# Scoring four quads of heads at once, a front ordered by arrivals, and the Silu table for three tiles, in a transformer block on eight cores

## What was changed

All four quads of a group are scored in one step, in four banks and four row groups of TensorE, so a group has one step in place of two and the banks are not alternated: a bank's next mask waits for its own exponential, and the scores wait for all four masks. At the front, the sines and the first tile's work stand ahead of the later units' in the streams, the copy of the centred weights and the first square move from VectorE to ScalarE, the transfers of the rope tables and the late weights wait for the last part of x, and the number of warm-up matmuls changes from 22 to 17. For tiles 1 to 3 the sigmoid by Exp, Ln and Exp, with its clamp and its product on VectorE, is replaced by one Silu read from PSUM, and the gate reads its other factor from PSUM; a load of the Silu table goes ahead and one of the Ln and Exp table behind. Tile 0 keeps its sigmoid. Banks of the tiles' later stages are assigned anew. The core of the diff:

```diff
-STEPS = tuple((g, a) for g in range(len(GROUPS)) for a in range(2))
-NS = len(STEPS)
+NG = len(GROUPS)
...
-POOL_NORMS, POOL_GATES, POOL_POWERS = 2, 2, 2
+POOL_NORMS, POOL_GATES, POOL_POWERS = 2, 1, 2
...
-        ATTN_BANK = (X, S0, X, S2)
-        WO_BANK = (Y, S1, Y, S3)
-        N2_BANK = (X, S0, X, S2)
-        UP_BANK = (Y, S1, Y, S3)
-        GATE_BANK = (X, S0, X, S2)
-        DOWN_BANK = (Y, S1, Y, S3)
-        X2T_BANK = (X, S0, X, S2)
-        SPEC2_BANK = (Y, S1, Y, S3)
+        ATTN_BANK = (X, X, S0, S2)
+        WO_BANK = (Y, Y, S1, S3)
+        N2_BANK = (X, X, S0, S2)
+        UP_BANK = (Y, Y, S1, S3)
+        GATE_BANK = (X, X, S0, S2)
+        DOWN_BANK = (Y, Y, S1, S3)
+        X2T_BANK = (X, X, S0, S2)
+        SPEC2_BANK = (Y, Y, S1, S3)
...
+            sp.wait_ge(x_in[len(UNITS) - 1], 16)
             sp.dma_start(cos_sin[:], tables).then_inc(tables_in, 16)
             sp.dma_start(late_sb[:], late).then_inc(late_in, 16)
...
-            def exp(u, b):
-                act.wait_ge(shifted, 2 * u + b + 1)
-                if u >= 2:
-                    act.wait_ge(turned, 2 * (u - 2) + b + 1)
-                blocks, cs = layout(u)
+            def exp(g, i):
+                act.wait_ge(shifted, QUADS * g + i + 1)
+                if g > 0:
+                    act.wait_ge(turned, QUADS * (g - 1) + i + 1)
+                blocks, cs = layout(g)
                 n = len(blocks) * cs
-                activation(prob[:, u % 2, b, 0:n], SCORE_BANK[2 * (u % 2) + b][:, 0:n], ACT.Exp).then_inc(exp_done, 1)
+                activation(prob[:, i, 0:n], SCORE_BANK[i][:, 0:n], ACT.Exp).then_inc(exp_done, 1)
+
+            def centred_weights():
+                act.wait_ge(spec_c_mm, 1)
+                activation(spec_c[:], MEAN_BANK[:, 0:2 * P], ACT.Copy).then_inc(spec_c_ready, 1)
+
+            def silu(t):
+                act.wait_ge(up_mm, t + 1)
+                activation(sig[:, t], UP_BANK[t][:, 0:PADDED], ACT.Silu).then_inc(silu_s, 1)
...
             turned_x(0)
+            centred_x()
+            sines()
             turned_x(1)
-            turned_x(2)
-            sines()
-            centred_x()
             act.preload_act_table_set("natural_log_exp_and_others")
             act.wait_ge(consts_dve, 5)
+            square()
             x_ln(0)
             x_ln(1)
             x_exp(0)
+            mag_ln(0)
+            centred_weights()
+            mag_exp(0)
+            turned_x(2)
+            x_exp(1)
             x_ln(2)
-            x_exp(1)
+            square(1)
             x_exp(2)
-            square(1)
-            square(2)
-            mag_ln(0)
-            mag_ln(1)
-            mag_exp(0)
-            mag_exp(1)
-            mag_ln(2)
-            mag_exp(2)
             yn_ln(0)
             y_ln(0)
             yn_exp(0)
+            mag_ln(1)
+            square(2)
+            mag_exp(1)
+            normedT(0)
             y_exp(0)
+            mag_ln(2)
             yn_ln(1)
+            mag_exp(2)
+            yn_exp(1)
             y_ln(1)
-            yn_exp(1)
             y_exp(1)
-            normedT(0)
+            split_heads(0, 0)
+            split_heads(0, 1)
+            split_heads(0, 2)
+            normedT(1)
             yn_ln(2)
             y_ln(2)
             yn_exp(2)
             y_exp(2)
-            normedT(1)
-            split_heads(0, 0)
-            split_heads(0, 1)
-            split_heads(0, 2)
+            spread_values(0, 0)
+            exp(0, 0)
+            exp(0, 1)
             normedT(2)
+            exp(0, 2)
+            exp(0, 3)
...
+            exp(4, 2)
             turned_x2(0)
-            o_copy(3)
-            h_ln(1)
-            square_2(0)
-            h_exp(1)
             x2_ln(0)
             x2_exp(0)
+            o_copy(2)
+            square_2(0)
+            exp(4, 3)
...
+            act.preload_act_table_set("silu_and_others")
             normed2T(3)
-            sigmoid_ln(1)
-            sigmoid_out(1)
-            sigmoid_exp(2)
-            sigmoid_ln(2)
-            sigmoid_exp(3)
-            sigmoid_out(2)
-            sigmoid_ln(3)
-            sigmoid_out(3)
-            turned_x2(1)
+            silu(1)
+            silu(2)
+            silu(3)
+            act.preload_act_table_set("natural_log_exp_and_others")
             x2_ln(1)
             x2_exp(1)
-            square_2(1)
+            turned_x2(1)
             x2_ln(2)
             x2_exp(2)
+            square_2(1)
             turned_x2(2)
+            x2_ln(3)
+            turned_x2(3)
+            x2_exp(3)
             mag2_ln(1)
...
             def gate(t):
-                dve.wait_ge(weighted_ready, t + 1)
+                dve.wait_ge(gate_mm, t + 1)
                 dve.wait_ge(silu_s, t + 1)
-                v.tensor_tensor(gated[:, t], weighted[:, t], sig[:, t], ALU.mult).then_inc(gated_dve, 1)
+                v.tensor_tensor(gated[:, t], GATE_BANK[t][:, 0:PADDED], sig[:, t], ALU.mult).then_inc(gated_dve, 1)
...
             x_stats_(2)
-            centred_weights()
-            square()
             power()
             x1_(0)
             x1_stats_(0)
+            norm1(0)
             x1_(1)
             x1_stats_(1)
-            norm1(0)
+            rotate(0, 0)
+            rope_first(0)
+            norm1(1)
+            rotate(0, 1)
+            last_heads()
+            rope_first(1)
             x1_(2)
             x1_stats_(2)
-            norm1(1)
-            rotate(0, 0)
-            rope_first(0)
-            rotate(0, 1)
-            rope_first(1)
-            last_heads()
-            rotate_both()
             maximum(0, 0)
             maximum(0, 1)
+            rotate_both()
+            maximum(0, 2)
+            maximum(0, 3)
+            turn(0, 0)
+            turn(0, 1)
+            turn(0, 2)
+            rotate(2, 0)
+            turn(0, 3)
+            rotate(2, 1)
             maximum(1, 0)
             maximum(1, 1)
-            turn(0, 0)
-            rotate(2, 0)
-            rotate(2, 1)
-            turn(0, 1)
+            maximum(1, 2)
+            maximum(1, 3)
             turn(1, 0)
             turn(1, 1)
+            turn(1, 2)
+            turn(1, 3)
...
             h_stats_(3)
-            norm2(2)
-            clamp_up(1)
             norm2(3)
-            x3_(0)
-            weight_up(1)
-            clamp_up(2)
-            clamp_up(3)
-            weight_up(2)
-            weight_up(3)
+            gate(1)
+            gate(2)
             sum_x2(1)
-            gate(2)
             x2_stats_(1)
...
+            def mask(g, i):
+
+                blocks, cs = layout(g)
                 n = len(blocks)
-                banks = [SCORE_BANK[2 * (u % 2) + b] for b in range(2)]
-                if u == 0:
+                if g == 0 and i == 0:
                     pe.wait_ge(first_made, 1)
-                if u == 1:
-                    pe.wait_ge(sq_out[0], len(UNITS) - 1)
-                if u >= 2:
-                    pe.wait_ge(exp_done, 2 * (u - 2) + 2)
-                for bank in banks:
-                    if cs == P:
-                        mm(bank[:, 0:n * P], ident_b[:, :], first_mask[:].rearrange("p j c -> p (j c)"), start=True, stop=True)
-                    else:
-                        mm(corners(bank, n), ident_b[:, :], corner[:].unsqueeze(1).to_broadcast([P, n, 2, BQ]),
-                           start=True, stop=True, skip_group_check=True)
-                if u == 0:
+                    pe.wait_ge(spec_c_ready, 1)
+                if g == 0 and i > 0:
+                    pe.wait_ge(sq_out[0], i)
+                if g > 0:
+                    pe.wait_ge(exp_done, QUADS * (g - 1) + i + 1)
+                bank = SCORE_BANK[i]
+                if cs == P:
+                    mm(bank[:, 0:n * P], ident_b[:, :], first_mask[:].rearrange("p j c -> p (j c)"), start=True, stop=True)
+                else:
+                    mm(corners(bank, n), ident_b[:, :], corner[:].unsqueeze(1).to_broadcast([P, n, 2, BQ]),
+                       start=True, stop=True, skip_group_check=True)
+
+            def score(g):
+
+                blocks, cs = layout(g)
+                n = len(blocks)
+                if g == 0:
                     pe.wait_ge(roped_dve[1], 1)
                     pe.wait_ge(heads_dve, 1)
                     pe.wait_ge(heads_act, 3)
-                if u == 2:
+                if g == 1:
                     pe.wait_ge(heads_act, 7)
-                if u == 4:
+                if g == 2:
                     pe.wait_ge(roped_pool[1], 1)
                     pe.wait_ge(heads_act, 11)
                 for m, j in enumerate(blocks):
                     low = max(BQ * j - P, 0)
                     keys = BQ * (j + 1) - low
-                    for b in range(2):
-                        part = slice(BQ * (2 * a + b), BQ * (2 * a + b + 1))
```

(243 more changed lines are left out.)

93 lines of the change are left out of this document (26 added, 67 removed).

## The program it belongs to

```
x = x + 0.5 * spectral(layernorm(x))      # sqrt((x C)^2 + (x S)^2), C = cos(theta + noise), S = sin(phi + noise)
h = x + attention(layernorm(x) * g1 + b1) # 16 heads of 8, RoPE, keys i-128 .. i, softmax
o = h + (silu(n @ w1) * (n @ w3)) @ w2    # n = layernorm(h) * g2 + b2, hidden size 352
x = x + o                                 # the residual around the whole block
x = x + 0.5 * spectral(layernorm(x))
# x: (8, 512, 128) float32
```

## Baseline

| | us |
|---|---|
| median of 3 runs (lowest, highest) | 79.06 (78.6, 79.22) |
| the profiled execution's own time | 79.0 |
| its span on the slowest core | 77.2 |
| TensorE busy, in the span | 64.1 |
| TensorE weight loads busy | 48.2 |
| VectorE busy | 51.1 |
| ScalarE busy | 47.0 |
| GpSimd busy | 18.3 |

### Its profile

The page is one execution under the profiler, slowest core; times in us unless marked ns, Lnnn a source line. Parts: engine busy times, 40 slices in busy tenths (PEclk is TensorE's granted clock), DMA queues, the critical chain, the costliest instruction groups (busy, mean ns, idle before and its releaser), DMA issues.

```text
span 77.2 us, 1886 instructions; the slowest of 8 cores (74.7 to 77.2 us)
## 1 busy us (share of the span) xinstructions
PE 64.1 (83%) x734; PEld 48.2 (62%) x734; DVE 51.1 (66%) x135; ACT 47.0 (61%) x134; POOL 18.3 (24%) x38
## 2 busy tenths in 40 slices
PE   0970499994699999999999999999999789978700
PEld 0320476631577877786887878987997569957300
DVE  2074307059856699956897689777895498787540
ACT  1520198498734499888553624391835979987950
POOL 6403300236895034000001130005002640502000
PEclk9999999999999999999999999999999999999996
DMA  0699830000000000000000000000000001000012
GB/s 0 210 173 264 297 129 0 0 0 0 4 4 0 8 0 0 8 0 0 0 8 0 0 0 8 0 0 0 8 0 0 0 0 34 0 8 0 0 34 68
DMA packets 1720, 2.45 MB, mean 32 GB/s; under 512 B 176, under 2 KB 1200, under 8 KB 1712
## 3 DMA queue, kind: packets, MB, share of 16 engines
q1 hardware_dynamic: 1424, 1.70, 7.3%
q10 hardware_dynamic: 288, 0.63, 3.3%
HBM read 2.07 MB, written 0.26 MB: 30 GB/s over the span
## 4 chain that ended last, share of the span: by engine, by line
PE 68%; DMA 9%; DVE 9%; ACT 6%; issue 2%; SPq 1%; DVEq 1%
PE ps L986 13%; PE ps L1020 12%; DMA xt<-x 9%; PE ps L997 8%; PE ps L937 5%; PE ps L892 4%; PE ps L1066 3%; PE ps L1072 3%; PE ps L918 3%; PE ps L1061 3%; ACT mag L337 2%; PE ps L1030 2%; PE ps L970 2%; DVE st L623 2%; PE ps L950 2%
## 5 line engine op out<-in xcount | busy, mean ns | idle before, releaser
L337 ACT ACTIVATE prob<-ps 128x480 f32<-128x480 f32 (+1 forms) x20 | 11.1, 575 | 8.3 <-PE ps L997 8.2
L706 DVE TENSOR_REDUCE nmax<-ps 128x3 fp32r<-128x480 f32 (+1 forms) x20 | 12.5, 653 | 3.8 <-PE ps L986 3.8
L717 DVE STREAM_TRANSPOSE prob_T<-prob 128x480 f32<-128x480 f32 (+1 forms) x20 | 12.7, 663 | 1.1 <-ACT prob L337 1.1
L986 PE MATMUL ps<-rope,q_heads 32*128 32x160 f32 (+4 forms) x128 | 11.0, 304 | 0.0
L986 PEld LDWEIGHTS ps<-rope,q_heads 32*128 32x128 f32 x128 | 8.7, 185 | 2.1 <-issue 2.1
L1020 PEld LDWEIGHTS ps<-prob_T,v_heads 128*36 128x36 f32 x256 | 8.8, 113 | 1.9 <-issue 1.5
L1020 PE MATMUL ps<-prob_T,v_heads 128*36 128x96 f32 (+3 forms) x256 | 9.9, 228 | 0.0
L887 PE MATMUL ps<-ident_b 128*128 128x512 bf16 x22 | 7.3, 470 | 1.9 <-POOL ident_b L245 1.9
L997 PE MATMUL ps<-nmax,ident_r 128*128 128x480 f32 (+1 forms) x20 | 8.5, 457 | 0.0
L337 ACT ACTIVATE xT<-ps 128x128 f32<-128x128 f32 (+1 forms) x7 | 2.0, 288 | 6.9 <-PE ps L892 6.9
L301 POOL TENSOR_TENSOR hxy<-h,x 128x128 f32<-128x128 f32 x4 | 1.8, 454 | 18.3 <-DVE h L731 18.3
(11 more groups left out here) (102 smaller groups left out, 121.1 us busy)
## 6 DMA issues: line engine op xcount, KB each, us to landing
late_sb<-late SPq DMA_DIRECT2D x1, 640.0 KB, 9.4
cos_sin<-tables SPq DMA_DIRECT2D x1, 512.0 KB, 8.4
qkv_sb<-qkv ACTq DMA_DIRECT2D x1, 358.0 KB, 5.8
raw<-angles ACTq DMA_DIRECT2D x1, 256.0 KB, 3.9
out<-x SPq DMA_DIRECT2D x4, 64.0 KB, 1.6
xt<-x SPq DMA_DIRECT2D x2, 64.0 KB, 3.5
xt<-x SPq DMA_DIRECT2D x1, 128.0 KB, 7.0
```

What stands on the lines that cost most here:

```text
L337: return nc.scalar.activation(*a, **k)
L706: v.tensor_reduce(nmax[:, u, b, 0:n], SCORE_BANK[2 * (u % 2) + b][:, 0:n * cs].rearrange("p (j c) -> p j c", c=cs), AX, ALU.max, negate=Tr ...
L717: v.transpose(dst, src).then_inc(turned, 1)
L986: ins = mm(banks[b][:, (m + 1) * cs - keys:(m + 1) * cs], q_heads[part, j].rearrange("p c n -> p (c n)"), rope[part, 1, low:low + keys], s ...
```

## Expected

The prediction took the front as bound by the last transfer of x, attention by TensorE, and the tail's TensorE as busy 3.48 of 4 us. 79.06 - 4.5 - 1.6 + 1.0 - 0.5 = 73.5 us, range 71.0 to 76.8.

## Measured

Change in run time: -11.2%.

The changed kernel takes 70.22 us (median; 70.02 to 71.31) against 79.14 us for the kernel before: ratio 0.888, 95% interval 0.882 to 0.893, or 8.9 us less.

What follows compares the result with a forecast made beforehand.

Steps and rivals of the forecast that it cites:

- the price of the scores: Attention: a group of three blocks, four quads in one step, takes 1.6 us instead of 2.02; -1.6 us over four groups.
- The front, taken as 4.5 us: Up to first scores: sines move 3.4 us forward, second tile's VectorE work follows the scores, another 1.1; -4.5 us.
- The arrival of x: Front: holding the 512 and 640 KB transfers back should land x earlier than 8.65 us; no separate size.
- That TensorE sets the pace in attention: Attention: TensorE is full, VectorE busy 6.50 of 8 us, so TensorE sets the pace.
- The single set of banks, taken as 1.0 us back: Attention: scores wait for all four exponentials of the last group, mostly covered by VectorE's transposes; +1.0 us.
- The tail, taken as 0.5 us: Tail: three Silu replace nine exponential passes, two table loads come in; only TensorE's last stall can go, -0.5 us.
- The strongest way to be slower: Attention and tail: TensorE waits some 2 us per later group, clock falls, table loads delay; about 82 us, slower 0.08.

## Looking back

### Why the direction was right and the gain too small

The forecast was 73.5 us, from 79.06 by 4.5 off the front, 0.6 net off attention and 0.5 off the tail. The time is 70.22 us. **The main cause of the gain is the front**, the stretch up to the first scores: with the old front put back into the changed kernel it took 75.55 us, so the front is worth 5.3 of the 8.9 us. **The step that failed is the price of the scores**: scoring four quads in one step was to save 1.6 us and saved 5.0, and attention became 2.5 us shorter in place of 0.6. That is 1.9 of the 3.3 us by which the forecast was off; the front, 5.3 in place of 4.5, is another 0.8. The 3.6 us that are not the front are attention, 2.5 us shorter (36.37 to 33.89), and the tail, 0.6 us (15.92 to 15.34); the last half microsecond is mostly that attention behind the old front is a little shorter still (33.5 us). On core 5 the front is 7.0 us shorter and not 5.3. Part of that is given back: those 0.4 us of attention, and 1.1 us of tail on some cores at a lower clock, which the run with the old front did not show (tail 15.3 to 15.4 us on all its cores).

**The front, taken as 4.5 us: right in kind, too small, and its parts were wrong.** The step was that the sines move 3.4 us forward, and that 1.1 more comes from VectorE no longer doing a second tile's work ahead of the scores. The sines moved by 3.7 us (9.69 to 5.98). But from the first tile's new x to the first scores it takes 6.3 us before (16.33 to 22.67) and 6.0 after (9.68 to 15.71), so the second part is 0.3 and not 1.1. What was missed stands in ScalarE's queue of the kernel before. Timeline of VectorE (the power of the first tile, then its new x), then of ScalarE, in the kernel before:

```profile
13.32 0.29 DVE L651 TENSOR_TENSOR mag<-sq 128x128 f32<-128x128 f32 x1
...
16.33 0.35 DVE L661 SCALAR_TENSOR_TENSOR x<-mag,rstd,xt 128x128 f32<-128x128 f32 x1 [2.73 <-ACT mag L337]
```
```profile
14.84 0.60 ACT L337 ACTIVATE sq<-ps 128x512 f32<-128x512 f32 x1 [1.11 <-PE ps L918]
15.33 0.68 ACT L337 ACTIVATE mag<-mag,const_col 128x128 f32<-128x128 f32 x2
```

And in the changed kernel:

```profile
8.29 0.29 DVE L655 TENSOR_TENSOR mag<-sq 128x128 f32<-128x128 f32 x1 [0.70 <-ACT sq L335]
...
9.68 0.35 DVE L661 SCALAR_TENSOR_TENSOR x<-mag,rstd,xt 128x128 f32<-128x128 f32 x1 [1.10 <-ACT mag L335]
```
```profile
8.71 0.39 ACT L335 ACTIVATE mag<-mag,const_col 128x128 f32<-128x128 f32 x1
```

The first tile's power was ready at 13.61 us, and its Ln waited until 15.33 behind a square of tiles 2 and 3, for which ScalarE itself stood idle 1.11 us. After the change the power ends at 8.58 and the Ln starts at 8.71. That is 1.6 us more. The remaining 1.3 to 1.4 us of the 7.0 on this core lie between the sines and the power; matmuls at a slower pace are part of it, as below. The engine was idle and the work was ready, but the queue's order stood between them. The parts are read from the two traces; no run puts one of them back alone.

**The arrival of x: right.** One wait that holds two later transfers back, put alone into the kernel before, took it to 76.96 us, 2.1 less. The same wait taken out of the changed kernel cost 1.0 us, with intervals that just touch. So in the final kernel most of the front's 5.3 us is the rest of the front's change: the order of the streams together with the copy and the square moved to ScalarE and the other number of warm-up matmuls, which were not separated.

**The scores, taken as 1.6 us over the four groups of three blocks and nothing in the first group: the step that failed.** It rested on reading the two nearly equal times of before, 1.01 us for three blocks and 1.09 for four shorter ones, as weight loads that row groups need not overlap. The scores of a group of three now take 1.03 us for four quads, against 2.02, and the first group 1.10 against 2.18 (from the start of the scores to the start of what follows them): 5.0 us in all. The groups of instructions of the whole kernel say the same, before (core 5) and then after (core 4) (count | busy us, mean ns | idle before):

```profile
L986 PE MATMUL ps<-rope,q_heads 32*128 32x160 f32 (+4 forms) x128 | 11.0, 304 | 0.0
L986 PEld LDWEIGHTS ps<-rope,q_heads 32*128 32x128 f32 x128 | 8.7, 185 | 2.1 <-issue 2.1
```
```profile
L975 PE MATMUL ps<-rope,q_heads 32*128 32x160 f32 (+4 forms) x128 | 5.6, 304 | 0.7 <-ACT q_heads L335 0.7
L975 PEld LDWEIGHTS ps<-rope,q_heads 32*128 32x128 f32 x128 | 4.4, 185 | 1.6 <-DVE rope L695 0.8
```

One load still takes 185 ns and one matmul record 304, but the time in which any is under way has halved for both: loads overlap as well as matmuls. The Trainium skill states it on the page "TensorEngine Tiling (Array Packing)", section "Key Properties": tiles work independently, and different tiles load weights and multiply in parallel. This trace agrees, with PEld at 4.4 us in place of 8.7.

The near equality was something else, a fixed part of each uninterrupted sequence of scores. Each score matmul leaves two records, so x24 is twelve matmuls. With the scores of a group issued as two passes back to back, each over two quads, its twelve matmuls take 1.40 us, where six took 1.01 before. So one matmul more costs 0.065 us with two row groups in turn, and 1.01 - 6 x 0.065 = 0.62 us is left that does not grow with the number. If that part is the same in the other orders, which is assumed, four row groups in turn cost (1.03 - 0.62) / 12 = 0.034 us each, and one row group, measured with the scores issued quad by quad, (2.15 - 0.62) / 12 = 0.128: 1 to 2 to 4. The first group, with sixteen narrower matmuls, bears it out: by these prices 1.16, 1.66 and 2.67 us with four, two and one row groups, measured 1.10, 1.60 and 2.56. So joining two steps into one saves 0.62 us per group, 3.1 us over five, and the four row groups 0.37 to 0.5 each, 2.0 us. Most of the scores' gain is from having one sequence and not two. What the fixed part consists of is not shown by these runs; the same section of that page says that a change of tiling mode drains TensorE, which fits, since the matmuls around the scores use the whole array.

**That TensorE sets the pace in attention: right.** With the same matmuls issued quad by quad, scores took 5.9 us more and attention 5.6 more on four cores (in two passes: 2.0 and 1.6).

**The single set of banks, taken as 1.0 us back: near in size.** Busy times of attention on core 5, before and after (PE, PEld, DVE, ACT, POOL):

```profile
22.67:59.04 36.37, 36.37 (x600) 29.65 (x599) 29.81 (x59) 21.29 (x51) 5.80 (x9) 1.00 0.01 2
```
```profile
15.71:49.60 33.89, 32.74 (x605) 26.11 (x605) 30.73 (x64) 23.06 (x61) 7.97 (x11) 1.00 0.01 3
```

TensorE is idle for 1.15 us where it was never idle. The waits of TensorE in the stretch name 0.6 us for the exponentials ahead of a bank's next mask and 0.3 for the gate's product, which has nothing to do with the banks (the first line lies ahead of the first scores, outside the stretch):

```profile
PE ps L975 <- ACT q_heads L335: 0.7, 1, 0.7
PE ps L954 <- ACT prob L335: 0.6, 3, 0.2
PE ps L1061 <- POOL gated L305: 0.3, 1, 0.3
```

No run kept two sets of banks with the joined steps, so what the single set costs is read from this idle time alone. Of the 5.0 us of scores, 2.5 show in the stretch. 1.15 is this idle time, and 1.1 is work that moved in: the projections of tile 1 stood ahead of the first scores and now follow them, while 0.4 us of masks moved out. The last 0.7 us was not itemised.

**The tail, taken as 0.5 us: right in sum (0.58), not in its reason.** It was to be one stall of TensorE. TensorE's named waits in the tail are 1.5 us before and 1.6 after, so no stall was saved. In fact the MLP of the late tiles starts 0.4 us later after the last weighing than before (3.7 us against 3.3), and what follows it is 1.0 us shorter. With the sigmoid and the old order of the tail back, the kernel took 71.59 us, 1.4 more; the two were not separated. The first table load holds up the transposed input of tile 3 and the first Silu behind it, and VectorE waits 1.87 us for that Silu. TensorE does not: it has other tiles' matmuls until 57.21 us and starts the first projection down at 57.30. The second load ends at 59.04, before the statistics that the next Ln needs (59.11). Timeline of ScalarE and of VectorE after:

```profile
54.45 1.28 ACT L592 ACT_TABLE_LOAD   x1
55.75 0.46 ACT L335 ACTIVATE n2T<-ps,qkv_sb 128x128 f32<-128x128 f32 x1
56.11 0.86 ACT L335 ACTIVATE sig<-ps 128x384 f32<-128x384 f32 x2
```
```profile
56.69 1.02 DVE L753 TENSOR_TENSOR gated<-ps,sig 128x384 f32<-128x384 f32 x2 [1.87 <-ACT sig L335]
```

**The strongest way to be slower** had TensorE waiting 2 us in each of the four later groups for the single set of banks. It waited 1.15 us in all, so that way was not near. A part of it came true where it was not priced: the granted clock falls in the tail of some cores. A row of the timeline of TensorE and the busy times of 55 to 58 us, core 4 of the changed kernel:

```profile
54.79 2.77 PE L1050 MATMUL ps<-n2T,late_sb 128*128 128x128 f32 x12
```
```profile
55.00:58.00 3.00, 3.00 (x16) 3.00 (x15) 0.63 (x3) 2.32 (x5) 0.30 (x1) 0.50 0.00 0
```

On core 0 the same matmuls took 1.65 us. The granted clock is 0.50 of full speed, the lower of the two levels (1.2 GHz), after TensorE had been busy for 1.24 of the 2 us ahead of it. Why it falls here is open: core 0 was busy for only 1.12 of the 2 us from 51 to 53 and kept 1.00. The tail is 1.1 us longer on core 4. In the profiled execution of the kernel before no core shows it: all tails are 15.92 or 15.93 us. The slowest core is timed, so this gives back an estimated 1.3 to 1.6 us: in the other three executions of the changed kernel the longest core spans 68.2 to 68.5 us, with a mean granted clock of 0.966 to 0.971, and the shortest 66.9. A late start of the scores may be part of that on some cores.

### What to carry to other kernels

Where an idle engine waits for late data while ready work stands behind it in its queue, follow that work to every engine's queue: here one reordered front was worth 5.3 us, and on one core the place looked at first, the sines, made up 3.7 of 7.0 us, and ScalarE's queue behind them held another 1.6. Price short matmuls on parts of the array as a fixed part per uninterrupted sequence plus a part per matmul, from two sequences of different length; then joining sequences and using more row groups are two gains, here 3.1 and 2.0 us. Before believing that double buffering is needed, add up what the other engines do meanwhile: with one set of banks TensorE idled 1.15 us of 33.89.

### What the hardware showed beyond expectation

- Matmuls that follow each other in one row group took 0.128 us each, in two row groups 0.065 and in four 0.034, weight loads included, with 0.62 us fixed per sequence (worked out above from sequences of 1.01, 1.40, 1.03 and 2.15 us, with one fixed part assumed for all). The Trainium skill gives 3.07 times for four tiles with 32 contraction rows and 512 columns ("TensorE: Matmul & The Clock Gate", section "Why this matters for your kernels"); here, with at most 160 columns and a weight load for each matmul, it is 3.7 without the fixed part and 2.1 with it.
- In the front, equal matmuls ran at two paces although the profile's granted clock reads 1.00. In the changed kernel with the old front put back, core 7 took 2.29 us for them (granted clock of 12 to 14 us: 1.00), after waiting 2.3 us for x; in the changed kernel core 1 took 1.53 us:

```profile
12.09 2.29 PE L914 MATMUL ps<-spec_c,xT 128*128 128x256 f32 x6
```
```profile
9.45 1.53 PE L903 MATMUL ps<-spec_c,xT 128*128 128x256 f32 x6 [1.00 <-ACT spec_c L335]
```

- The moment at which the pace rises differs from core to core. In the kernel before with only the hold added, the statistics of the last part of x start at 6.88 us on core 0 and 6.84 on core 1, these matmuls take 2.67 and 1.53 us, and the first scores start at 20.91 and 18.79. In the kernel before, the record does show it on core 1: granted clock 0.59 from 10 to 12 us, the matmuls 2.36 us.
